# Third attention of a four-layer kernel: where the values of key blocks 2 and 3 are made

## The chip, the cores and the metric

The kernel runs on the 8 cores of one Trainium2 chip, one image per core, and the cores do not talk to each other. The metric is the device time in microseconds (us) of the slowest core. Engines: PE is TensorE (PEld its weight loads), DVE is VectorE, ACT is ScalarE, POOL is GpSimd, SP is SyncE.

## The reference, cut to what matters

Each core holds one image of 64 channels and 64x64 = 4096 pixels and takes it through four layers: an attention with quantised activations, an attention on distances, two binary convolutions, and a third attention. The change is in the third one:

```python
f = jnp.einsum('kc,bcn->bkn', wq, xf)      # 8 rows
g = jnp.einsum('kc,bcn->bkn', wk, xf)      # 8 rows
h = jnp.einsum('oc,bcn->bon', wv, xf)      # the values, 64 rows
scores = jnp.einsum('bkn,bkm->bnm', f, g)
beta = jax.nn.softmax(scores, axis=1)
o = jnp.einsum('bcn,bnm->bcm', h, beta)
out = gamma[0] * o + xf
```

## The kernel before

**Tiling.** The 4096 columns are cut into 4 blocks of 1024 (`BLOCKS`) and the keys into 32 chunks of 128 (`CHUNKS`). A layer's loop has 128 steps, one for each chunk of each block. A step of the third attention: PE makes a chunk's scores for the block's 1024 queries (`score`, L1079, two matmuls into a ring of three PSUM banks), ACT takes their exponential (L917, two instructions) into one of 6 buffers `probs`, and two steps later PE multiplies the chunk's values with them (`weigh`, L1132, four matmuls, into the bank `ps_o`). The softmax's denominators come from sums of `probs`: most chunks are added on POOL (`pool_part_of_sums`, L708), some by accumulating DMAs that POOL issues (`queue_part_of_sums`, L726 and L728), a few on PE (`add_up`, L1145).

**Maxima.** Before a block's scores can be made, the maximum of its scores must be known. For blocks 1 to 3 this runs beside the steps of the block before: PE makes scores (L1225), DVE reduces them (L1296). At the block's end DVE reduces the columns to one (`own_maxima`, L1414), POOL splits the result into two float16 parts (L685, L667, L669), PE lays it out as rows (L988), DVE adds them to the queries (L1421). For block 0 there is no block before, so the maxima stand alone ahead of the loop, in four slots of eight pairs each (`wide_maximum`): PE makes a difference (L1200) and a plain score tile (L1208), ACT takes the difference's positive part (`find_excess`, L868), DVE adds and reduces (L1291). A pair uses two banks of a ring of three bank pairs, so PE can begin a pair's plain tile only when DVE is done with the pair three before it.

**Values.** A step "v" of block j is done by `transposed_values` on PE (L980: eight matmuls of 128x128 in float32, into one PSUM bank) and by `take_values` on ACT (L787: one copy of 128x512 into `values`). `weigh` waits for the values of key block j only at chunk 8j of block 0.

**Slots.** The program is one list of slots. Each engine goes through the slots in order and does in each what is laid out for it. `m = MIDDLE_WORK` is the first slot of the convolutions, the loop of the third attention begins at `START[3] = m + 26`. On PE a slot runs: score, rows, first maximum, weigh, other maxima, tasks. On ACT: exponentials, then the tasks of the slot before, then the excesses of the maxima. The maxima of block 0 are laid out in slots m+17 to m+20; the own maxima in m+22, the rows in m+23.

The banks that the values steps use are `SPARE` (`ps_d`), which the denominators also use, and `SUMS` (`ps_o`), which `weigh` fills from its first step on. Before, values of key blocks 0 and 1 are laid out in slots m+16 and m+17, those of 2 and 3 in slots 2 and 5 of the loop.

Of the kernel before, what the change touches and what calls it, by code (L numbers as in the profile page):

```python
# [150 lines left out]
SPARE, MAX_BANK, SUMS = 4, 5, 7  # L151
# [3 lines left out]
START = {0: 12}  # L155
# [51 lines left out]
def lay(slot, *task):  # L207
    TASKS[slot].append(task)
# [12 lines left out]
def lay_out_wide_maxima(L, slots):  # L221

    for keys, slot in enumerate(slots):
        MAXIMA[slot] += [(L, 0, keys * QCHUNKS + qc) for qc in range(QCHUNKS)]
# [16 lines left out]
def lay_out_maxima(L):  # L241

    for j in range(BLOCKS):
        start = START[L] + (j - 1) * CHUNKS
        end = start + LAST_MAXIMA[L] + 1 if j else START[L] - 4
        rows = start + 30 if j else end + 1
        OWN[end], ROWS_OF_MAXIMA[rows], SHIFT[rows if L == 3 and j else rows + 1] = (L, j), (L, j), (L, j)
        if j:
            for n, lo, hi in maxima_by_slot(L, j):
                MAXIMA[start + n] += [(L, j, i) for i in range(lo, hi)]  # L250


def lay_out_rest(L):

    for slot, j in ((2, 2), (5, 3)):
        lay(START[L] + slot, "v", L, j, None, SPARE)


def lay_out_layer_1():

    for j in range(BLOCKS):
        e = START[0] + (j + 1) * CHUNKS
        close = j == BLOCKS - 1
        if close:
            zq, wp, xq, qk, own = 2, 6, 7, 12, 17
            banks = (MAX_BANK, SPARE, MAX_BANK, MAX_BANK + 1, MAX_BANK, MAX_BANK + 1)
            values_at, rows_at = (13, 14), (20, 21)
        else:
            zq, wp, xq, qk, own = (3, 8, 9, 15, 27) if j < BLOCKS - 2 else (3, 10, 11, 19, 29)
            banks = (SPARE,) * 6  # L270
            values_at, rows_at = ((18, 21), (31, 34)) if j < BLOCKS - 2 else ((22, 25), (33, 36))
        lay(e + zq, "zq", j)
        lay(e + wp, "wp", j, banks[0])
        lay(e + xq, "xq", j)
        lay(e + qk, "qk", 1, j, banks[1])
        for t in range(2):
            lay(e + values_at[t], "v", 1, j, t, banks[2 + t])
            lay(e + values_at[t] + 2, "square", j, t)
            lay(e + values_at[t] + 2, "norms", j, t)
            lay(e + rows_at[t], "rows", j, t, banks[4 + t])  # L280
        lay(e + own, "own", j)
    lay(START[1] + 48, "conv_prep", 0)
    lay(START[1] + 56, "conv_prep", 1)


def lay_out_middle():

    m = MIDDLE_WORK
    for slot, count in WARM:
        lay(m + slot, "warm", count)  # L290
    for j in range(BLOCKS):
        lay(m + j, "mix", j, j)
        lay(m + j, "sign", 0, j)
        lay(m + j + 1, "below", 0, j)
    for i in range(2):
        for j in range(BLOCKS):
            s = m + 3 + 5 * i + j
            lay(s, "conv", i, j, j)
            lay(s + 1, "bend", i, j)
            lay(s + 2, "join", i, j)  # L300
            if i == 0:
                lay(s + 2, "sign", 1, j)
                lay(s + 3, "below", 1, j)
    lay(m + 7, "warm", 12)
    lay(m + 11, "warm", 8)
    for slot, j, bank in ((12, 0, SPARE), (13, 1, SUMS), (14, 2, SPARE), (15, 3, SUMS)):
        lay(m + slot, "tiles", j, bank)
        if j == 0:
            lay(m + slot, "turned")
    lay(m + 16, "v", 3, 0, None, SPARE)  # L310
    lay(m + 17, "v", 3, 1, None, SUMS)
    lay_out_wide_maxima(3, (m + 17, m + 18, m + 19, m + 20))


lay_out_start()
lay_out_maxima(0)
lay_out_layer_1()
lay_out_middle()
lay_out_maxima(3)
lay_out_rest(3)  # L320

# [1366 lines left out]
```

## Time and profile before

| | |
|---|---|
| median of 3 runs | 819.76 us (819.09 to 877.15) |
| profiled execution, its own time | 818.13 us |
| span of its slowest core (core 4) | 816.2 us |
| spans of the 8 cores | 816.0, 814.2, 815.9, 815.0, 816.2, 813.2, 814.7, 813.0 us |
| mean granted clock of the cores | 0.987 to 0.991 |

A span reaches from a core's first to its last instruction; the time has 1.9 us more around it. The three attentions and the convolutions follow each other; the third attention's first maxima begin near 569 us of core 4's span, its loop near 594 us.

### The profile page before, as it was taken

How to read it: one execution, taken by the hardware profiler on the slowest of the kernel's cores; microseconds unless marked ns; L12 is line 12 of the kernel's file. 1: busy time of each engine (PE TensorE's matmuls, PEld its weight loads, DVE VectorE, ACT ScalarE, POOL GpSimd, SP SyncE). 2: the span in 40 equal slices, each digit the busy share in tenths (PEclk: the TensorE clock that was granted, in tenths of full speed). 3: DMA queues.
4: the chain of work that ended last, by engine and by line, in shares of the span. 5: the costliest groups of instructions: out<-in, count | busy, mean ns of one | idle time of the engine just before them, and what ended most of it. 6: DMA issues, size and time to landing. Idle time of an engine off the chain costs nothing.

```text
span 816.2 us, 13133 instructions; the slowest of 8 cores (813.0 to 816.2 us)
## 1 busy us (share of the span) xinstructions
PE 758.0 (93%) x4931; PEld 223.1 (27%) x4931; DVE 504.7 (62%) x742; ACT 596.8 (73%) x849; POOL 610.2 (75%) x420
## 2 busy tenths in 40 slices
PE   5889999999989889999999999988899989989997
PEld 2243333333333313221122221253232222222222
DVE  7779878877736665059340030188969879788362
ACT  1566665675687699999999999546857657657683
POOL 8708889779769776879889899642069788788595
PEclk9999999999999999999999999999979999999999
DMA  5104835836810000000000000000008638358242
GB/s 140 38 23 107 163 76 129 173 73 133 166 32 8 14 1 21 1 1 0 1 1 1 0 1 1 1 1 1 1 26 167 117 101 157 67 135 161 53 84 46
DMA packets 17632, 49.46 MB, mean 61 GB/s; under 512 B 3104, under 2 KB 5792, under 8 KB 17568
## 3 DMA queue, kind: packets, MB, share of 16 engines
q0 software_dynamic: 11520, 41.95, 24.9%
q1 hardware_dynamic: 6048, 6.67, 3.0%
q8 instruction: 39, 0.64, 0.3%
q14 instruction: 25, 0.20, 0.1%
HBM read 2.86 MB, written 1.05 MB: 5 GB/s over the span
## 4 chain that ended last, share of the span: by engine, by line
PE 58%; issue 12%; DVE 11%; ACT 9%; POOL 8%; DMA 1%; SPq 0%; ACTq 0%; DVEq 0%; POOLq 0%
PE ps_o L1132 20%; PE ps_s L1079 11%; PE ps_o L1108 9%; PE ps_m L1225 6%; POOL sum_p L708 6%; ACT probs L892 4%; PE ps_s L1225 3%; PE ps_d L1145 3%; ACT sim L912 2%; DVE sim L1291 2%; ACT probs L917 1%; DVE padded L557 1%; DVE maxes L1296 1%; PE ps_d L980 1%; PE ps_d L1176 1%
## 5 line engine op out<-in xcount | busy, mean ns | idle before, releaser
L708 POOL TENSOR_TENSOR sum_p<-sum_p,probs 128x1024 f32<-128x1024 f32 x171 | 428.3, 2505 | 36.8 <-ACT probs L917 17.7
L917 ACT ACTIVATE probs<-ps_s 128x512 f32<-128x512 f32 x512 | 276.9, 596 | 134.5 <-PE ps_s L1079 127.3
L1132 PE MATMUL ps_o<-probs,values 128*64 128x512 f32 x1024 | 279.1, 624 | 13.9 <-ACT probs L892 9.6
L1296 DVE TENSOR_REDUCE maxes<-ps_m 128x1 f32<-128x512 f32 x252 | 167.4, 685 | 30.9 <-PE ps_m L1225 27.5
L1079 PE MATMUL ps_s<-q,k 128*128 128x512 f16 x512 | 155.5, 384 | 4.5 <-ACT probs L917 2.9
L912 ACT ACTIVATE sim<-ps_s 128x1024 f32<-128x1024 f32 x128 | 130.1, 1094 | 7.3 <-PE ps_s L1079 7.2
L892 ACT ACTIVATE probs<-sim 128x2048 f32<-128x2048 f32 x64 | 126.8, 1982 | 2.0 <-POOL sum_p L708 1.9
L1296 DVE TENSOR_REDUCE maxes<-ps_s 128x1 f32<-128x512 f32 x132 | 90.7, 687 | 24.9 <-PE ps_s L1225 15.9
L1225 PE MATMUL ps_m<-k,q 96*128 96x512 f16 (+1 forms) x252 | 86.9, 394 | 3.3 <-DVE maxes L1296 2.8
L1108 PE MATMUL ps_o<-probs,values 128*32 128x256 f32 x1024 | 82.3, 393 | 0.3 <-ACT unnorm L787 0.3
L617 DVE COPY unnorm<-ps_o 128x512 f32<-128x512 f32 x4 | 2.8, 692 | 127.6 <-PE ps_d L1145 83.5
L1132 PEld LDWEIGHTS ps_o<-probs,values 128*64 128x64 f32 x1024 | 51.4, 135 | 101.2 <-issue 56.7
L728 POOL DMA_DIRECT2D sum_v<-probs x67 | 64.6, 972 | 16.1 <-ACT probs L917 12.9
L1079 PEld LDWEIGHTS ps_s<-q,k 128*128 128x128 f16 x512 | 36.9, 97 | 119.6 <-issue 44.0
L1548 DVE TENSOR_TENSOR sum_v<-sum_v,probs 128x1024 f32<-128x1024 f32 x26 | 51.1, 1964 | 24.5 <-ACT probs L917 15.8
L708 POOL TENSOR_TENSOR sum_p<-probs 128x1024 f32<-128x1024 f32 x12 | 29.3, 2445 | 49.3 <-ACT probs L917 34.2
L1079 PE MATMUL ps_s<-k,q 32*128 32x512 f16 x256 | 52.0, 395 | 1.2 <-ACT probs L917 1.2
L1225 PE MATMUL ps_s<-k,q 96*128 96x512 f16 (+1 forms) x132 | 51.6, 391 | 0.8 <-DVE maxes L1296 0.6
L1225 PEld LDWEIGHTS ps_m<-k,q 96*128 96x128 f16 (+1 forms) x252 | 20.9, 94 | 75.5 <-DVE maxes L1296 66.3
L685 POOL TENSOR_SCALAR own<-own 128x8 f32<-128x8 f32 x8 | 3.7, 466 | 48.2 <-DVE own L1414 48.2
L1108 PEld LDWEIGHTS ps_o<-probs,values 128*32 128x32 f32 x1024 | 20.3, 108 | 52.4 <-issue 38.7
L1291 DVE CUSTOM_DVE_ANT_0 sim<-ps_s,sim 128x512 f32<-128x512 f32 x44 | 29.0, 688 | 8.9 <-ACT sim L868 8.3
(222 smaller groups left out, 732.0 us busy)
## 6 DMA issues: line engine op xcount, KB each, us to landing
sum_v<-probs POOLq DMA_DIRECT2D x80, 512.0 KB, 4.6
xin<-in_x SPq DMA_DIRECT2D x4, 256.0 KB, 7.6
out<-x SPq DMA_DIRECT2D x4, 256.0 KB, 3.4
q<-high SPq DMA_DIRECT2D x28, 32.0 KB, 1.9
k<-high SPq DMA_DIRECT2D x28, 32.0 KB, 1.9
x<-in_convn SPq DMA_DIRECT2D x1, 576.0 KB, 8.6
q<-low SPq DMA_DIRECT2D x14, 32.0 KB, 2.1
k<-low SPq DMA_DIRECT2D x14, 32.0 KB, 2.4
```

The lines of the kernel that those rows point to most:

```text
L708: tt(total[:, :], other, probs_of(L, g), ALU.add).then_inc(pool_sum[L], 1)
L728: pool.dma_start(total, probs_of(L, g), accum_op=ALU.add).then_inc(queue_sum[L][chain], 16)
L892: act.activation(probs[:, to:to + 2, :], sim[:, at:at + 2, :], ACT.Exp).then_inc(probs_ready[1], 1)
L912: act.activation(sim[:, g % 4, :], s_tile(g), ACT.Exp).then_inc(sim_ready, 1)
L917: act.activation(probs_of(L, g)[:, bank(t)], landing(score_bank(L, g, t)), ACT.Exp)\
L1079: mm = pe.matmul(ps_s[:, at, :], keys, queries, start=True, stop=True)
L1108: mm = pe.matmul(ps_o[D * a:D * (a + 1), col:col + width], left, right[:, a * width:(a + 1) * width], start=(c == 0 and n == 0), stop=(las ...
L1132: mm = pe.matmul(ps_o[half(t), :], values[L][:, c, :], probs_of(L, g)[:, bank(t)], start=(c == 0), stop=(c == CHUNKS - 1))
L1225: pe.matmul(landing(at), left, right, start=True, stop=True).then_inc(max_ready[L], 1)
L1291: dve.tensor_tensor_reduce(excess(i), landing(pair_banks(i)[0]), excess(i), 1.0, LEAST, ALU.add, ALU.max, maxes[:, at:at + 1]).then_inc(ma ...
L1296: dve.tensor_reduce(maxes[:, at:at + 1], landing(max_bank(L, i)), AX.X, ALU.max).then_inc(max_taken[L], 1)
L1548: tt(total, other, probs_of(L, g), ALU.add).then_inc(vector_sum[L], 1)
```

## The change

The values of key blocks 2 and 3 are laid out in slots m+18 and m+19, beside the maxima of block 0, and no longer in slots 2 and 5 of the loop. Their banks are `SPARE` and `SUMS` where both used `SPARE`. The instructions stay the same in kind and number. `lay_out_rest` goes, as nothing is left in it.

```diff
-def lay_out_rest(L):
-
-    for slot, j in ((2, 2), (5, 3)):
-        lay(START[L] + slot, "v", L, j, None, SPARE)
...
     lay(m + 16, "v", 3, 0, None, SPARE)
     lay(m + 17, "v", 3, 1, None, SUMS)
+    lay(m + 18, "v", 3, 2, None, SPARE)
+    lay(m + 19, "v", 3, 3, None, SUMS)
     lay_out_wide_maxima(3, (m + 17, m + 18, m + 19, m + 20))
...
 lay_out_maxima(3)
-lay_out_rest(3)
```

## Rows read from the trace of the kernel before

**Rows 1.** Page, part 1: busy time and instructions of each engine.

```profile
PE 758.0 (93%) x4931; PEld 223.1 (27%) x4931; DVE 504.7 (62%) x742; ACT 596.8 (73%) x849; POOL 610.2 (75%) x420
```

**Rows 2.** Chain that ended last, core 4: start us, length us, what.

```profile
600.60 1.91 PE ps_d L980 x8
...
606.83 1.09 PE ps_d L980 x8
...
643.15 0.70 DVE maxes L1296
643.94 0.41 PE ps_m L988 x8
```

**Rows 3.** Timeline, core 4, first maxima: start, length, engine, line.

```profile
574.58 1.05 PE L980 MATMUL ps_o<-wall,x 128*128 128x128 f32 x8
574.82 0.69 DVE L1291 CUSTOM_DVE_ANT_0 sim<-ps_s,sim 128x512 f32<-128x512 f32 x1
575.43 0.69 DVE L1291 CUSTOM_DVE_ANT_0 sim<-ps_s,sim 128x512 f32<-128x512 f32 x1
575.67 0.60 ACT L787 ACTIVATE values<-ps_o 128x512 f32<-128x512 f32 x1 [0.69 <-PE ps_o L980]
...
576.89 0.69 DVE L1291 CUSTOM_DVE_ANT_0 sim<-ps_m,sim 128x512 f32<-128x512 f32 x1 [0.77 <-ACT sim L868]
...
583.79 1.21 ACT L868 ACTIVATE sim<-ps_s 128x512 f32<-128x512 f32 x2
```

**Rows 4.** Timeline, core 4, end of the first maxima and loop start.

```profile
592.91 0.62 PE L988 MATMUL ps_m<-ident,own_parts 128*32 128x128 f16 x8 [2.65 <-POOL own_parts L669]
...
600.53 1.98 PE L980 MATMUL ps_d<-wall,x 128*128 128x128 f32 x8
...
602.44 0.39 PE L1079 MATMUL ps_s<-k,q 32*128 32x512 f16 x2
...
602.94 1.08 ACT L917 ACTIVATE probs<-ps_s 128x512 f32<-128x512 f32 x2 [4.16 <-PE ps_s L1079]
...
603.77 0.39 PE L1079 MATMUL ps_s<-k,q 32*128 32x512 f16 x2
...
603.91 0.60 ACT L787 ACTIVATE values<-ps_d 128x512 f32<-128x512 f32 x1
...
607.85 0.39 PE L1079 MATMUL ps_s<-k,q 32*128 32x512 f16 x2
```

**Rows 5.** Timeline of POOL, core 4, first block of the loop.

```profile
599.92 2.36 POOL L708 TENSOR_TENSOR sum_p<-sum_p,probs 128x1024 f32<-128x1024 f32 x1
604.17 4.79 POOL L708 TENSOR_TENSOR sum_p<-sum_p,probs 128x1024 f32<-128x1024 f32 x2 [1.89 <-ACT probs L917]
...
609.59 2.35 POOL L708 TENSOR_TENSOR sum_p<-sum_p,probs 128x1024 f32<-128x1024 f32 x1
...
642.12 0.81 POOL L685 TENSOR_SCALAR own<-own 128x8 f32<-128x8 f32 x1
...
643.29 0.23 POOL L669 TENSOR_TENSOR own_parts<-own,own_parts 128x8 f16<-128x8 f32 x1
```

**Rows 6.** Windows, core 4: PE, PEld, DVE, ACT, POOL busy, clock, DMA, GB/s.

```profile
602.00:604.00 2.00, 2.00 (x14) 0.70 (x13) 0.69 (x1) 1.06 (x3) 0.27 (x1) 0.93 0.00 0
```

**Rows 7.** Windows, core 0, same columns.

```profile
600.00:602.00 2.00, 2.00 (x17) 0.84 (x15) 0.69 (x1) 0.90 (x2) 0.92 (x1) 0.99 0.00 0
```

**Rows 8.** Windows, core 3, same columns.

```profile
604.00:606.00 2.00, 2.00 (x12) 0.30 (x8) 1.44 (x3) 1.24 (x3) 1.88 (x2) 0.82 0.00 0
```

**Rows 9.** Timeline, core 0: rows ahead of blocks 0 and 1.

```profile
591.77 0.41 PE L988 MATMUL ps_m<-ident,own_parts 128*32 128x128 f16 x8 [2.64 <-POOL own_parts L669]
...
642.11 0.41 PE L988 MATMUL ps_m<-ident,own_parts 128*32 128x128 f16 x8 [0.82 <-DVE maxes L1296]
```

**Rows 10.** Timeline, core 3: rows ahead of blocks 0 and 1.

```profile
591.03 0.62 PE L988 MATMUL ps_m<-ident,own_parts 128*32 128x128 f16 x8 [2.64 <-POOL own_parts L669]
...
644.00 0.41 PE L988 MATMUL ps_m<-ident,own_parts 128*32 128x128 f16 x8 [0.82 <-DVE maxes L1296]
```

## The prediction

> **What bounds the kernel now.** I read the page's busy times first. The reader is to see that PE is busy for 93% of the span and that POOL and ACT, the next two, are at 75% and 73% [rows 1]. A share says nothing of a single stage, so I then followed the chain of waits through the two stages that the change touches: the first maxima of the third attention (about 570 to 592 us on core 4, the slowest core) and the first block of its loop (about 594 to 644 us).
>
> In the loop's first block the chain runs nearly all the time on PE. Both values steps that the change takes away lie on it: 1.91 us for block 2 and 1.09 us for block 3 [rows 2]. They are the same eight matmuls. The first ran at the lower of the two clock levels (1.2 GHz), the second at the upper one (2.4 GHz). The clock of core 4 is back at full at about 602.3 us: the window 602 to 604 has a mean granted clock of 0.93, so 0.28 us of its 2 us were at half [rows 6].
>
> In the first maxima the bound is DVE. The reader is to see its instructions start 0.61 us apart (574.82, 575.43), and that this rhythm breaks once, at a values step [rows 3]. ACT is close behind it: two of its excesses take 1.21 us, so 0.61 us for each pair [rows 3]. PE has more room there, as it waits for banks that DVE frees.
>
> **The change part by part.** It moves 16 matmuls and two ACT copies. No DMA is moved, nothing on POOL, DVE or SP, and no wait is added that is not already there for blocks 0 and 1.
>
> *Added: two values steps in the first maxima.* The step that stands there now, of key block 1, shows the price. PE spends 1.05 us on it (start 574.58), ACT waits 0.69 us for it and then copies for 0.60 us, and behind that copy on ACT's queue stands the next excess, for which DVE waits [rows 3]. DVE started at 575.43 and would have gone on at 575.43 + 0.61 = 576.04; it went on at 576.89. That is 0.85 us lost. DVE has no slack to win it back in (its own pitch is what sets the pace), so the loss stays until the own maxima. The two new steps stand in the same place of the next two slots: after eight pairs on PE, ahead of the next eight excesses on ACT, with the same ring of bank pairs. Their landing banks are free by then: the copies out of them are a slot old. So I take 2 x 0.85 = 1.70 us. Bounds: if ACT's copy alone counted, 2 x 0.60 = 1.2 us; if PE's matmuls and the copy came one after the other with nothing beside them, 2 x (1.05 + 0.60) = 3.3 us. I take 1.70, as it is the same step in the same queue order. Behind it the drain of the maxima, the own maxima, POOL's split and the rows follow unchanged, only later.
>
> *Removed: the step of block 2 in the loop.* Its 1.91 us are at half clock, from 600.53 to the scores at 602.44 [rows 4]. What comes into that place is the loop's next step. If the clock rises at the same moment as before, that next work runs at half clock for as long as the removed matmuls did, and half of it, 0.96 us, is won. If the rise came with the amount of work done, the full 1.91 us are won. The traces of three cores speak for the moment and not for the amount: the same program has its rise at about 600.0 us on core 0 (0.99 in the window 600 to 602), at 602.3 us on core 4 and at 604.7 us on core 3 (0.82 in the window 604 to 606) [rows 6 to 8], while their loops begin within 2 us of each other (rows of block 0 at 591.77, 592.91 and 591.03) [rows 4, 9, 10]. I take 0.96 us and keep 1.91 us as the other end.
>
> The Trainium skill, "TensorE: Matmul & The Clock Gate", Part 1, says the same against this change: the warm-up budget is a time and not a number of matmuls, so matmuls taken out of a slow stretch are replaced by others that run slowly. By that rule the term is 0.96 us; by the chain's row alone it would be 1.91 us.
>
> *Removed: the step of block 3 in the loop.* At full clock, 1.09 us on the chain [rows 2], up to the scores at 607.85 [rows 4]. The two copies on ACT (0.60 us, for example at 603.91) stand between exponentials. ACT had idled for 4.16 us ahead of the pair of exponentials before that copy, and scores come 1.33 us apart (602.44, 603.77) against 1.08 us of exponentials [rows 4], so I cost the copies at nothing; if that room were not there, they would be worth up to 2 x 0.60 = 1.2 us more.
>
> *What is late next: POOL.* Its sums in this block run nearly without a break, and two facts bound what it gives. The pair of sums at 604.17 waited 1.89 us for the exponentials of chunk 3, and POOL was free at 599.92 + 2.36 = 602.28 [rows 5]. Without the step of block 2 those scores start at about 600.5 instead of 602.44, at half clock, so their exponentials are done near 602.3, and POOL starts near 602.4: 1.8 us earlier, all that it can give. The step of block 3 brings POOL nothing, since it goes from the sum at 604.17 to the one at 609.59 on its own pace: 4.79 us of sums and the issue of a DMA. From 604.17 to the own maxima at 642.12 are 37.95 us of POOL's queue; 1.8 us earlier there means that the split parts are ready 1.8 us earlier, at 643.29 + 0.23 - 1.8 = 641.7 [rows 5]. PE laid out the rows at 643.94, after DVE's last reading [rows 2], so it had 0.42 us to spare over POOL. PE can then come up to 1.8 + 0.42 = 2.2 us earlier before it waits for POOL. My sum asks for 0.96 + 1.09 = 2.05 us. It just fits; anything above 2.2 us would be swallowed there.
>
> *Sum.* +1.70 - 0.96 - 1.09 = -0.35 us. The profiled execution took 818.13 us; the same edit on it gives 817.8. The median of the runs shown is 819.76, 1.6 us above the profiled one, and the prediction is made against the median: 819.76 - 0.35 = 819.4 us.
>
> **The rivals.**
>
> *The loop gives more.* The rise of the clock moves with the work, and the copies on ACT turn out to have been felt. Then PE wins 1.91 + 1.09 = 3.00 us and with the copies 4.2 us, cut to 2.2 us by POOL if the working above holds, uncut if POOL's queue has hidden waits for exponentials that shrink too. For it: both steps are on the chain in full length. Against: the three cores, and POOL's queue. Time: 1.70 - 3.00 = -1.3, 818.5 us, and -2.5, 817.3 us, at the far end.
>
> *Slower: the clock of the loop's start comes back later.* Everything behind the maxima shifts 1.70 us later, against a clock whose rise is not tied to the loop's start: it comes 8.3 us after the rows of block 0 on core 0, 9.4 us on core 4 and 13.7 us on core 3. Between the rows of blocks 0 and 1 lie 50.34 us on core 0, 51.03 us on core 4 and 52.97 us on core 3 [rows 2, 4, 9, 10]. If the slowest core lands on the case of core 3, the block costs 1.94 us more: -0.35 + 1.94 = +1.6, 821.4 us. It decides from the point where the rise comes more than about 0.7 us later than now, as 0.7 us at half clock costs the 0.35 us of the forecast gain. Against: the metric is the slowest of eight cores, which already holds most of the bad luck, and core 3, with the latest rise, was not the slowest (815.0 us against 816.2). The other way the same spread gives up to 0.69 us, the case of core 0: 818.7 us. I add that a tail of about 1 us to either side comes from how the cores' later stages fall; the cores' spans differ by 3.2 us in one execution (813.0 to 816.2).
>
> *Slower: the loop gives less than the maxima lose.* If POOL or DVE paces the block already, the step of block 3 wins nothing and the sum is 1.70 - 0.96 = +0.74, 820.5 us. For it: POOL's queue is unbroken exactly where that step stands. Against: the chain runs over PE, and PE has 0.42 us over POOL at the rows.
>
> *The maxima absorb the steps.* If PE's room let the eight matmuls pass unseen, only the copies would count, 1.2 us, and the sum is 1.2 - 2.05 = -0.85, 818.9 us. Against: the break of the rhythm at the step that is there now.
>
> That the change does not do what it says I do not weigh: the steps are in the list of slots or not, and nothing else decides where they run.
>
> **How the numbers follow.** The forecast (-0.35, with -1.0 to +0.4 around it) 0.45; the loop gives more 0.13; the maxima absorb 0.07; the loop gives less 0.17; the clock comes back later 0.18. The likeliest time is 819.4 us. The range takes in the far end of the first rival and the later clock with some of its tail: 817.2 to 822.0 us. A change of 2% would be 16 us, which is about what a measurement of this kernel can tell from no change; all cases lie within 3 us. So within 2% is 0.98, and 0.01 is left for either side.
>
> **What the profile of the changed kernel would show.** The first maxima: three breaks in DVE's rhythm, each of 0.77 us idle before L1291 and released by ACT, and from the first start of L1291 to the own maxima 1.70 us more than now. The loop: no L980 after 594 us, the scores of chunks 3 and 6 in a row with no gap of a values step, the distance from the rows of block 0 to those of block 1 on core 4 shorter than 51.03 us by 2.05, to 49.0 us, if the rise of the clock stands as far behind the rows as now. POOL: the idle time before the third sum shorter by 1.8 us, and no idle time there from then on. If the rows of block 1 wait for POOL's split (L669) instead of DVE's L1296, the gain was cut there. The prediction is wrong if a break in the maxima is far from 0.85 us, if the block is shortened by less than 1.7 or more than 2.4 us at the same clock, or if the idle stretch ahead of the rows of block 0 (2.65 us [rows 4]) changes.

## The result and the profile after

The changed kernel takes 0.9976 of the time of the kernel before (95% interval 0.9967 to 0.9985), 2.0 us less (1.2 to 2.7): medians of 818.46 and 820.38 us over 22 runs each. A second set, run beside three other kernels, gave 0.9976 again (0.9964 to 0.9987). Ratios here compare the fast runs alone; 3 of the 22 before and 2 of the 22 after took 853 to 891 us at a lower clock. The prediction had 0.35 us less. So the sign is right and the time lies in the stated range, but the interval of the gain (1.2 to 2.7 us) leaves out both the 0.35 us and the whole band from -1.0 to +0.4 us around it, and 1.6 us of gain are to be explained.

The stages are read best from the distances between the same instruction on each core, since these leave out where a core happened to stand before. The first maxima and the loop start of core 4 of the changed kernel, with the rows laid out ahead of blocks 0 and 1 (L983 here, L988 before), in the timeline (start, length, engine, line):

```profile
568.62 0.68 DVE L1286 CUSTOM_DVE_ANT_0 sim<-ps_s,sim 128x512 f32<-128x512 f32 x1
...
579.59 0.60 ACT L782 ACTIVATE values<-ps_d 128x512 f32<-128x512 f32 x1 [0.69 <-PE ps_d L975]
580.81 0.69 DVE L1286 CUSTOM_DVE_ANT_0 sim<-ps_s,sim 128x512 f32<-128x512 f32 x1 [0.77 <-ACT sim L863]
...
585.33 0.60 ACT L782 ACTIVATE values<-ps_o 128x512 f32<-128x512 f32 x1 [0.69 <-PE ps_o L975]
586.56 0.69 DVE L1286 CUSTOM_DVE_ANT_0 sim<-ps_s,sim 128x512 f32<-128x512 f32 x1 [0.77 <-ACT sim L863]
...
591.57 0.19 DVE L1409 TENSOR_REDUCE own<-maxes 128x8 f32<-128x32 f32 x1
...
592.79 0.41 PE L983 MATMUL ps_m<-ident,own_parts 128*32 128x128 f16 x8 [2.64 <-POOL own_parts L664]
...
641.59 0.41 PE L983 MATMUL ps_m<-ident,own_parts 128*32 128x128 f16 x8 [0.82 <-DVE maxes L1291]
```

Both added steps show the pattern of [rows 3]: ACT idles 0.69 us for PE, copies for 0.60 us, and DVE idles 0.77 us until ACT's next excess. From the first DVE instruction (568.62) to the own maxima (591.57) are 22.95 us; before it was 21.23 us, and both are the same on every core to 0.02 us. That is +1.72 us for two steps, where 1.70 was predicted. The idle stretch ahead of the rows of block 0 is 2.64 us, as before (2.65).

Block 0, from the rows at 592.79 to those at 641.59, takes 48.80 us. Before it took 51.03 us on this core [rows 2, 4], but there the clock came back 9.4 us behind the rows and here 10.9 us behind them. On cores with the same return of the clock (10.5 to 11.6 us) the kernel before took 51.76 us (7 cores of three executions) and the changed one 48.85 (7 of two): 2.9 us less, where the prediction had 2.05 and named more than 2.4 us at the same clock as a sign of being wrong.

The missing part shows where a slot ends. Core 4 before: the last maximum of slot 2 (L1225) starts alone at 600.00, the values step follows at 600.53, and the next scores stand behind it, at 602.44 [rows 4].

```profile
600.00 0.60 PE L1225 MATMUL ps_m<-k,q 32*128 32x512 f16 x1
```

Core 4 after, the same place, with no step between:

```profile
599.68 0.60 PE L1220 MATMUL ps_m<-k,q 32*128 32x512 f16 x1
599.68 0.61 PE L1074 MATMUL ps_s<-k,q 32*128 32x512 f16 x2
599.69 0.60 PE L1220 MATMUL ps_s<-k,q 32*128 32x512 f16 x1
600.22 1.98 PE L1127 MATMUL ps_o<-probs,values 128*64 128x512 f32 x4
...
602.13 0.61 PE L1074 MATMUL ps_s<-k,q 32*128 32x512 f16 x2
...
604.17 0.39 PE L1074 MATMUL ps_s<-k,q 32*128 32x512 f16 x2
...
605.50 0.39 PE L1074 MATMUL ps_s<-k,q 32*128 32x512 f16 x2
```

The maximum and both scores now start at the same time, 599.68, and the next weighing at 600.22. All four have operands of 32 rows (32*128, 32x512) and run side by side. So a values step at the end of a slot had cost its eight matmuls and also the maximum that could no longer hide under the scores: 0.53 us at half clock (600.00 to 600.53). At full clock it was 0.32 us, as the step in slot 5 shows on core 4 before:

```profile
606.44 0.38 PE L1225 MATMUL ps_m<-k,q 32*128 32x512 f16 x1
606.76 1.16 PE L980 MATMUL ps_d<-wall,x 128*128 128x128 f32 x8
```

From the maximum at 606.44 to the scores at 607.85 [rows 4] are 1.41 us: that is the step's price at full clock. For the step at half clock the price follows from the loop's pace. One slot takes 2.45 us at half clock (scores at 599.68 and 602.13 above) and 1.33 us at full (604.17 and 605.50), so time taken out of the half-clock stretch gives back 1.33/2.45 = 0.54 of itself: 0.54 x (0.53 + 1.91) = 1.3 us, as an estimate from these rows. On 17 of the 24 cores before, the eight matmuls ran at half clock to their end and took 2.01 us up to the scores; with these it is 1.4 us.

The other half of the picture is core 6, the slowest of this execution, where the clock was back 7.9 us behind the rows:

```profile
595.08 0.41 PE L983 MATMUL ps_m<-ident,own_parts 128*32 128x128 f16 x8 [2.65 <-POOL own_parts L664]
...
644.48 0.41 PE L983 MATMUL ps_m<-ident,own_parts 128*32 128x128 f16 x8 [1.40 <-POOL own_parts L664]
```

Block 0 takes 49.40 us there, more than on core 4 although the half-clock stretch was shorter (6.8 against 10.2 us). Its chain:

```profile
610.90 0.32 PE ps_s L1220
611.37 0.61 ACT probs L912
...
626.29 7.24 DMA sum_v<-probs
...
642.75 0.98 POOL own L680
644.48 0.41 PE ps_m L983 x8
```

From 612 us on, the chain runs mostly over POOL and its DMAs, ends in POOL's own maxima, and PE waits for POOL's split (L664) and no longer for DVE (1.40 us). ACT waits for buffers that DMA sums still read (waits, 596 to 645 us: total, times, longest):

```profile
ACT probs L912 <- DMA sum_v<-probs: 3.0, 2, 2.0
POOL sum_v L723 <- DMA sum_v<-probs: 1.7, 3, 0.8
```

POOL itself waits 1.7 us there for its own DMA sums, and on core 4 not at all. Why these sums land late where the clock is early is not shown.

So with the values steps out of the loop two paces lie close together. Where the clock is late, PE sets 48.8 to 49.0 us; where it is early, POOL's queue sets 48.9 to 49.5 us. The kernel before followed its clock: 50.3 us at a return after 8.3 us, 51.0 at 9 to 10, 51.8 at 11, 52.9 at 13.5. A straight line through its 24 cores (46.70 us plus 0.455 us for each us of the return) meets every one to 0.13 us; below, "against the line" means the difference from it at a core's own return of the clock. The changed kernel stays between 48.8 and 49.5 us on all 16 cores. Against the line its gain is 1.4 us on average at returns of 7.9 to 8.6 us, 1.9 us at 9.5 and 2.9 us at 10.9 to 11.3. A return at 13.6 us did not occur in it.

The late clock itself: before, the half-clock stretch lasted 13.6 us on 8 cores of 24. Here is one, core 7 of a repeat (windows: busy times, then granted clock, DMA share, GB/s):

```profile
590.00:610.00 20.00, 18.57 (x83) 6.15 (x83) 11.55 (x19) 8.80 (x17) 11.12 (x9) 0.66 0.07 26
665.00:680.00 15.00, 13.37 (x59) 2.58 (x57) 11.65 (x17) 7.62 (x15) 11.50 (x7) 0.77 0.65 147
```

And core 4 of the changed kernel, the same windows:

```profile
590.00:610.00 20.00, 16.44 (x80) 3.56 (x79) 15.17 (x29) 9.83 (x19) 13.23 (x10) 0.74 0.07 27
665.00:680.00 15.00, 13.36 (x75) 2.92 (x73) 13.21 (x21) 8.97 (x17) 11.45 (x9) 0.89 0.75 150
```

No stretch of the changed kernel lasted more than 10.2 us on 16 cores. The second window of each shows another fall, inside block 1 (25.5 and 27.0 us behind its rows), of which more below.

### The profile page after: what moved, and what is told of

Its sections match the earlier page's. It is cut to its first block, busy times and chain, and to the rows that moved or that the text cites. A ratio compares the mean times of both kernels' runs of the same rounds, so it can differ in the third digit from the quotient of the medians.

```text
span 817.1 us, 13133 instructions; the slowest of 8 cores (813.8 to 817.1 us)
## 1 busy us (share of the span) xinstructions
PE 755.8 (92%) x4931; PEld 222.6 (27%) x4931; DVE 504.3 (62%) x742; ACT 596.1 (73%) x849; POOL 610.2 (75%) x420
## 3 DMA queue, kind: packets, MB, share of 16 engines
q0 software_dynamic: 11520, 41.95, 24.9%
## 4 chain that ended last, share of the span: by engine, by line
PE 55%; issue 13%; DVE 10%; ACT 9%; POOL 9%; DMA 2%; SPq 0%; ACTq 0%; DVEq 0%; POOLq 0%
PE ps_o L1127 17%; PE ps_s L1074 11%; PE ps_o L1103 9%; POOL sum_p L703 7%; PE ps_m L1220 5%; ACT probs L887 4%; PE ps_d L1140 3%; PE ps_s L1220 3%; ACT sim L907 2%; DVE sim L1286 2%; DMA sum_v<-probs 2%; ACT probs L912 2%; DVE padded L552 1%; PE ps_m L939 1%; POOL sum_v L723 1%
## 5 line engine op out<-in xcount | busy, mean ns | idle before, releaser
L1291 DVE TENSOR_REDUCE maxes<-ps_s 128x1 f32<-128x512 f32 x132 | 90.6, 687 | 22.6 <-PE ps_s L1220 13.5
```

Source lines behind the costliest of these rows:

```text
L1291: dve.tensor_reduce(maxes[:, at:at + 1], landing(max_bank(L, i)), AX.X, ALU.max).then_inc(max_taken[L], 1)
```

## The experiments

Distances are means over the eight cores of a profile unless said otherwise: "maxima" is from the first DVE instruction of the first maxima to the own maxima, "block 0" from the rows ahead of block 0 to those ahead of block 1. Before: 21.23 and 51.83 us (24 cores). After: 22.95 and 48.98 us (16 cores).

**1. Only block 2 moved.**

```diff
     lay(m + 17, "v", 3, 1, None, SUMS)
+    lay(m + 18, "v", 3, 2, None, SPARE)
...
-    for slot, j in ((2, 2), (5, 3)):
+    for slot, j in ((5, 3),):
```

> Only the values of key block 2 go to the first maxima (slot m+18); block 3 stays in slot 5 of the loop. Theory A (each values step in the loop costs its matmuls and, because it stands between a slot's last maximum and the next slot's scores, which otherwise run side by side on different rows of the array, one maximum more; then the clock takes back half of what is won at half clock): the first maxima take 21.23 + 0.86 = 22.1 us from the first DVE reduction to the own maxima, and the distance from the rows of block 0 to those of block 1, at a rise of the clock near 11 us behind the rows, is about 1.5 us less than 51.8, so 50.3 us. Rival B (the prediction's sizes, matmuls alone): 22.1 us and 50.8 us. Rival C (nothing of the sort, the extra gain came from the clock only): 22.1 us, and the distance follows the rise alone. In time: -0.7 us under A, 0 under B.

Measured: 0.9965 (0.9952 to 0.9978). Maxima 22.09 us, +0.86 for one step. Block 0 with a return of the clock at 9 to 10 us: 49.63 us against 51.04 before, 1.4 less; at 10.6 us, core 6:

```profile
592.73 0.41 PE L989 MATMUL ps_m<-ident,own_parts 128*32 128x128 f16 x8 [2.64 <-POOL own_parts L670]
...
642.79 0.41 PE L989 MATMUL ps_m<-ident,own_parts 128*32 128x128 f16 x8 [0.82 <-DVE maxes L1297]
```

50.06 us, 1.5 us less against the line, and over the 16 cores of this kernel's two profiles (returns of 8.4 to 10.6 us) the gain against the line is 1.3 to 1.6 us, 1.4 on average. Theory A's 1.5 holds and B's 1.0 does not, nor does C, as the distance is shorter at the same return. It agrees with the 1.3 to 1.4 us worked out from the rows above, so nothing is left over for the copy on ACT. The kernel is faster than the changed one, which the last part of this section explains.

**2. Slot 5 emptied, slot 2 kept.**

```diff
     lay(m + 17, "v", 3, 1, None, SUMS)
+    lay(m + 19, "v", 3, 2, None, SUMS)
...
-    for slot, j in ((2, 2), (5, 3)):
+    for slot, j in ((2, 3),):
```

> One values step (key block 2) stands in slot m+19 of the first maxima, the other (key block 3) in slot 2 of the loop, none in slot 5, so this is the other half: the full-clock step of the loop is gone. Theory A: first maxima 22.1 us; the distance between the rows of blocks 0 and 1 is 1.4 us less than before at the same rise of the clock, 1.09 us for the matmuls and 0.28 us for the broken overlap, so about 50.4 us where before it was 51.8. Rival B (matmuls alone, 1.09): 50.7 us. Rival D (POOL paces the block, so a step taken out at full clock brings nothing): 51.8 us. In time: -0.5 us under A, -0.2 under B, +0.9 under D.

Measured: 0.9999 (0.9986 to 1.0012). Maxima 22.08 us. Block 0 did not get shorter at all: at a return of the clock at 9 to 10 us it takes 51.46 us, where before it took 51.04. Both A and B miss, D is nearest and even it expected no loss. Core 0:

```profile
593.08 0.62 PE L989 MATMUL ps_m<-ident,own_parts 128*32 128x128 f16 x8 [2.64 <-POOL own_parts L670]
...
644.62 0.41 PE L989 MATMUL ps_m<-ident,own_parts 128*32 128x128 f16 x8 [1.38 <-POOL own_parts L670]
```

```profile
612.86 1.09 ACT probs L918 x2
...
626.26 7.44 DMA sum_v<-probs
...
642.90 0.99 POOL own L686
644.62 0.41 PE ps_m L989 x8
```

PE comes earlier, but POOL does not: its third sum starts 11.2 us behind the rows here and 11.3 us on core 4 before [rows 4, 5]. ACT waits for buffers held by a DMA sum (7.44 us on the chain), and the rows wait 1.38 us for POOL. POOL waits 1.9 us for its own DMA sums, against 0.7 us on core 4 before; why they land later, and with that the loss of 0.4 us, is not shown. The step of block 3 in slot 5 had been hidden beside POOL's queue. It became worth something only together with the other one. That this is because POOL can then start chunk 3 earlier is how I read it; no run shows it alone.

**3. Both steps left in the loop, ahead of the slot's later maxima on PE.**

```diff
+                in_loop = now and now[0] == 3
+                for t in TASKS[slot]:
+                    if in_loop:
+                        task(*t)
                 for of in MAXIMA[slot][1:]:
                     maximum(*of)
                 for t in TASKS[slot]:
-                    task(*t)
+                    if not in_loop:
+                        task(*t)
```

> The kernel before, with both values steps left in slots 2 and 5 of the loop, but on PE ahead of the slot's later maxima and not behind them, so that the last maximum and the next slot's scores stand next to each other again. Theory A: each step costs less by one maximum's own time, about 0.3 us at full clock and 0.5 at half clock, and the distance between the rows of blocks 0 and 1 falls by about 0.6 us at the same rise of the clock (51.8 to 51.2 us); the first maxima stay at 21.23 us. Rival B: no change of either, 51.8 us, or longer if DVE now gets its maxima later. In time: -0.5 us under A, 0 under B.

Measured: 0.9960 (0.9946 to 0.9974). Maxima 21.23 us. Block 0 at a return of 9 to 10 us (6 cores of its two profiles): 50.50 against 51.04, 0.54 less; against the line 0.6 us less on average at 8.0, at 9 to 10 and at 10.1 to 11.0 us. Core 2:

```profile
592.33 0.62 PE L988 MATMUL ps_m<-ident,own_parts 128*32 128x128 f16 x8 [2.64 <-POOL own_parts L669]
599.42 2.08 PE L980 MATMUL ps_d<-wall,x 128*128 128x128 f32 x8
601.43 0.57 PE L1225 MATMUL ps_m<-k,q 32*128 32x512 f16 x1
601.43 0.57 PE L1079 MATMUL ps_s<-k,q 32*128 32x512 f16 x2
601.44 0.56 PE L1225 MATMUL ps_s<-k,q 32*128 32x512 f16 x1
601.93 1.08 PE L1132 MATMUL ps_o<-probs,values 128*64 128x512 f32 x4
```

The values step now follows the weighing at 599.42, and behind it the maximum and the scores start together (601.43). No instruction is saved; the order alone gives 0.6 us in block 0, which is theory A's broken overlap: 0.54 x 0.53 = 0.29 us in slot 2 and 0.32 us in slot 5. The whole kernel gained more than that, 3.3 us, since block 1 was shorter too (experiments 11 and 12).

**4. Both steps behind the last pair of the first maxima.**

```diff
-    lay(m + 18, "v", 3, 2, None, SPARE)
-    lay(m + 19, "v", 3, 3, None, SUMS)
+    lay(m + 21, "v", 3, 2, None, SPARE)
+    lay(m + 21, "v", 3, 3, None, SUMS)
```

> The changed kernel, but the values of key blocks 2 and 3 are laid out in slot m+21, behind the last pair of the first maxima, where PE waits for the drain of the maxima, the own maxima and POOL's split (2.65 us without work). My theory (the steps in the first maxima cost 0.85 us each because DVE waits for the excess behind ACT's copy): the first maxima fall back to 21.23 us, the rows of block 0 still come 1.22 us behind the own maxima, and the loop keeps its gain (48.8 to 49.5 us between the rows of blocks 0 and 1): 1.7 us faster than the changed kernel, 3.5 us faster than before. Rival: PE's two steps (2.1 us) do not fit and delay the rows of block 0, by up to 1 us. Second rival, the clock: PE is without work for under 1 us instead of 2.65 us, and the half-clock stretch at the start of the loop is shorter or gone; the block then still takes 48.8 us or more if POOL sets its pace.

Measured: 0.9943 (0.9926 to 0.9959). Maxima 21.23 us, block 0 48.78 us. Core 0:

```profile
589.78 1.05 PE L975 MATMUL ps_d<-wall,x 128*128 128x128 f32 x8
590.67 1.06 PE L975 MATMUL ps_o<-wall,x 128*128 128x128 f32 x8
590.87 0.60 ACT L782 ACTIVATE values<-ps_d 128x512 f32<-128x512 f32 x1 [0.69 <-PE ps_d L975]
...
591.36 0.19 DVE L1409 TENSOR_REDUCE own<-maxes 128x8 f32<-128x32 f32 x1
...
592.59 0.41 PE L983 MATMUL ps_m<-ident,own_parts 128*32 128x128 f16 x8 [0.86 <-POOL own_parts L664]
...
640.94 0.41 PE L983 MATMUL ps_m<-ident,own_parts 128*32 128x128 f16 x8 [0.84 <-DVE maxes L1291]
```

The steps run from 589.78 to 591.73 while DVE drains the maxima, the rows still come 1.23 us behind the own maxima, and PE waits 0.86 us where it waited 2.65. Both the cost in the maxima and the cost in the loop are gone. The rival of a delayed block 0 falls. The second rival holds in part: the half-clock stretch is 3.4 or 6.8 us long, and block 0 is on the mean only 0.2 us shorter than in the changed kernel.

**5. Block 1's step out of the maxima too.**

```diff
-    lay(m + 17, "v", 3, 1, None, SUMS)
-    lay(m + 18, "v", 3, 2, None, SPARE)
-    lay(m + 19, "v", 3, 3, None, SUMS)
+    lay(m + 21, "v", 3, 1, None, SUMS)
+    lay(m + 21, "v", 3, 2, None, SPARE)
+    lay(m + 24, "v", 3, 3, None, SUMS)
```

> As the run before, and the values of key block 1 too: blocks 1 and 2 in slot m+21, block 3 in slot m+24 behind the rows of block 0, ahead of the loop. My theory: no values step is left in the first maxima, so they take 21.23 - 0.85 = 20.4 us; the step behind the rows runs while DVE adds the shift (0.7 us), and costs 0.3 us at full clock or 1.2 us at half clock of what is won. Time 0 to 0.6 us less than the run before. Rival: the step behind the rows costs more than the 0.85 us won, and this kernel is slower than the run before by up to 1 us.

Measured: 0.9941 (0.9925 to 0.9956), no different from the run before. Maxima 20.37 us, 0.86 less: the third step priced alike. Block 0 49.51 us, 0.7 more. On core 1 the clock did not fall at the loop's start (windows, then ACT's waits in 596 to 645 us):

```profile
588.00:590.00 2.00, 1.14 (x16) 0.88 (x14) 0.53 (x3) 1.08 (x2) 0.65 (x3) 1.00 0.00 0
...
594.00:604.00 10.00, 9.70 (x57) 2.27 (x57) 9.79 (x17) 6.89 (x13) 9.73 (x5) 1.00 0.01 2
```

```profile
ACT probs L912 <- PE ps_s L1074: 9.8, 20, 2.4
ACT probs L912 <- DMA sum_v<-probs: 6.9, 5, 2.1
```

Even so its block 0 took 49.53 us. ACT waited 6.9 us for DMA sums. With the clock at full from the rows on, POOL and its DMAs are the bound. The distance here also holds the step of block 3, which now stands behind the rows; how the 0.7 us divide between the two is not shown.

**6. The gap filled with matmuls on constants, on top of the change.**

```diff
     lay(m + 19, "v", 3, 3, None, SUMS)
+    lay(m + 21, "warm", 12, SPARE)
```

> The changed kernel with 12 matmuls of 128x512 on constant data added in slot m+21 (2.6 us at full clock, into a bank that nobody reads), so PE has work while it waits for the rows of block 0. It prices the half-clock stretch. Theory P (POOL sets the pace of the block once the clock is early, as cores 2 and 6 of the changed kernel show with 49.4 us): the granted clock stays at 1.00 or comes back earlier, and the distance between the rows of blocks 0 and 1 does not fall under 48.8 us, so the time stays within 0.5 us of the changed kernel. Rival Q (PE alone is the bound and the half-clock stretch costs what its matmuls lose): the block takes 46 to 47 us and the time falls by 2 to 3 us.

Measured: 0.9990 (0.9976 to 1.0004). The half-clock stretch shrank to 3.4 us on every core, and block 0 still took 49.09 us (48.64 to 49.62): theory P, and rival Q's 46 to 47 us do not occur. The whole kernel did not get faster. The clock fell again on all eight cores: on six within 1 us of the rows of block 1, which wait 1.7 to 1.8 us for POOL here, for 6.8 us in one piece or in two (block 1 of 56.8 to 57.0 us), and on two only some 27 us behind them, for 3.4 us (55.4 us).

**7. The changed kernel again.**

> The changed kernel once more, beside the three above on the same chip, for the spread of its clock over another eight cores. Expected: first maxima 22.94 us on every core; rows of block 0 to rows of block 1 between 48.8 and 49.5 us, near 48.8 us where the clock rises 10.9 us behind the rows and near 49.4 us, paced by POOL, where it rises 8 us behind them; time 0.24% under the kernel before.

Measured: 0.9976 (0.9964 to 0.9987). Maxima 22.95 us, block 0 48.96 us (48.87 to 49.12). As expected.

**8. One sum off POOL, on top of experiment 4.**

```diff
-                 3: [[16, 29, 30, 31]] * (BLOCKS - 1) + [[27, 29, 30, 31]]}
+                 3: [[4, 16, 29, 30, 31]] + [[16, 29, 30, 31]] * (BLOCKS - 2) + [[27, 29, 30, 31]]}
```

> The kernel with both values steps in slot m+21, and in block 0 the sum of chunk 4 is made by PE (four matmuls, 0.57 us on the chain) and no longer by POOL (2.4 us). Theory: once the values steps are out of the loop, POOL's queue with its DMAs paces block 0, on which ACT waits. Then taking 2.4 us off POOL and putting 0.57 us on PE ends ACT's waits for the DMA sums, and the distance between the rows of blocks 0 and 1 falls from 48.3 to 49.4 us to about 47.8 to 48.6 us, by up to 1 us on the cores with an early clock and less on the others. Rival: PE is the bound everywhere and the block grows by 0.57 us.

Measured: 0.9968 (0.9955 to 0.9980), slower than experiment 4. Waits on core 1:

```profile
ACT probs L912 <- PE ps_s L1074: 14.1, 26, 2.2
POOL sum_v L723 <- DMA sum_v<-probs: 1.8, 2, 1.1
ACT probs L912 <- DMA sum_v<-probs: 0.5, 1, 0.5
```

ACT waits for one DMA sum, 0.5 us; on the core of experiment 4 with the same return of the clock (core 5) it was 0.9 us. So the waits shrink, but they were not ended, as the theory had it, and the rows still wait for POOL. The block took 48.34 us only on this core, with the clock back at 7.7 us (0.5 less than the like core of experiment 4), and 49.7 us at 10.7 to 11.1 us (48.5 there at 10.5): 1.2 us more, twice the four matmuls and more than the rival's 0.57. Theory and rival each have the direction right on some cores, and neither the size on the others. In block 0 PE can't take this sum for nothing; no other engine was tried.

**9 and 10. The kernel before, twice.**

> The kernel before once more, for the spread of its clock and of the stages over another eight cores. Expected: first maxima 21.23 us on every core; rows of block 0 to rows of block 1 near 51.0 us where the clock rises 9.5 us behind the rows and up to 53 us where it rises 13.6 us behind them; block 1 either 53.9 or 55.4 us, block 2 either 53.5 or 54.8 us, by whether the clock falls at its start.

> The same kernel a third time, for the same reason and with the same numbers. If the falls of the clock at the starts of blocks 1 and 2 belong to the kernel, the same cores or the same number of them show it; if they belong to the execution, the number changes from one to the next.

Measured: 821.23 and 821.34 us. Maxima 21.23 us; block 0 50.9 to 52.9 us, by the clock as expected. The clock fell inside block 1 on 5 and on 4 cores (6 in the first profile). The expectations put these falls at the starts of blocks 1 and 2; the traces have them 25.4 to 27.1 us behind the rows of block 1, just behind a wait of PE for DVE that every one of these kernels has at that place. Core 0 of the first profile, whose rows of block 1 stand at 642.11 [rows 9], has it at 666.99, and its clock fell at 668.4 us:

```profile
666.99 0.39 PE L1225 MATMUL ps_m<-k,q 32*128 32x512 f16 x1 [1.39 <-DVE maxes L1296]
```

And a case that I had not named appeared: block 1 of 57.0 us, on three cores. The slowest core of both executions (spans of 819.4 us) was one of these.

**11 and 12. Experiments 3 and 1 again, for the falls of the clock.**

> The kernel with the values steps ahead of the slot's later maxima once more. In its first execution the clock fell at the start of block 1 on none of eight cores, where the kernel before has it on 16 of 24. If these falls hang on the kernel's own timing, none or one of eight cores shows it again, and block 1 takes 53.9 us on the others; if they hang on the execution, about five of eight show 55.4 us.

> The kernel with only the values of block 2 moved once more, for the same question: none of eight cores had the fall at block 1 in its first execution. Kernel's timing: none or one again. Execution: about five of eight.

Measured: falls in block 1 on one core of eight and on none. With the first executions that is 1 of 16 for experiment 3 and 0 of 16 for experiment 1, against 15 of 24 before (not 16, as the expectation has it), 8 of 16 after and 8 of 8 in experiment 2. So how many cores have the fall hangs on the kernel, and a fall costs 1.5 us (55.4 against 53.9). Over 100 cores of all kernels but the one with filler matmuls (four cores of experiment 5 had no fall at the loop's start and are left out), what sets the two cases apart is the distance from the clock's return to the rows of block 1: from 39.5 to 41.2 us the fall came on 1 core of 53, at shorter or longer distances on 45 of 47. The bounds were read from these same cores, so this describes them and was not tested on others. From 3 us behind the rows of block 1 up to that place, PE's waits over 0.4 us are the same on all but one of them, the 1.4 us wait 24.9 us behind the rows of block 1 among them. Experiment 1 is faster than the changed kernel because of this and of its 0.86 us, against 0.5 us that it loses in block 0: block 1 took 53.86 us on the mean of 16 cores there, 54.63 after and 55.01 before.

## Why the prediction was right, and where it was off

The time was right by its range, 818.46 us in 817.2 to 822.0, and the case held likeliest was not the one that came. A gain of 2.0 us lies where the first rival stood (-1.3 to -2.5 us), which had a chance of 0.13, and of that rival's reasons one half holds: POOL's queue had hidden waits for exponentials. The rise of the clock did not move with the work, and the copies on ACT were not felt. By its own sign the prediction was wrong on block 0, which got shorter by 2.9 us at a late clock and by 1.3 us at an early one, both outside 1.7 to 2.4. That the sign came out right is in part luck: with an early clock the block gained 1.3 us against the 1.7 us that the maxima lost, and only the cores with a later clock, which the prediction had held as the rival that costs, made up for it.

*The first maxima.* Right: 2 x 0.85 predicted, 1.72 us measured. The same step stood in the same queue order, and the row of it carried over unchanged.

*The step of block 2, 0.96 us.* This term was mis-sized. Alone it brings 1.4 us. The reasoning that work taken out of a half-clock stretch gives back about half of its time stands: the share is 0.54 by the loop's own pace, so the matmuls are worth 1.0 us (0.54 x 1.91), and the full 1.91 + 0.53 us would be far more than was seen. But the step was more than its matmuls: it kept a maximum from running under the scores, another 0.3 us. The row that shows it, the scores beside a maximum in other slots, was in the trace before. I read the length on the chain as the whole price.

*The step of block 3, 1.09 us.* The step failed as the prediction put it, a term of its own. Alone it is worth nothing (-0.4 us). Beside the other one it is worth 1.4 us against the line with a late clock (1.4 us without slot 2's step, 2.9 us without both), which is its price of 1.41 us on PE, and under 0.1 us with an early one (49.11 to 49.08). The third rival had that POOL paces the block; it was right for the early clock. The two terms are no sum.

*POOL's cap of 2.2 us.* Right in kind and bound to one clock. At a return of 9.5 us the block got shorter by 1.9 us (51.04 to 49.12, one core), with an early one by 1.3, and there the rows wait for POOL, the sign that was named. With a later clock the cap is not there, since POOL itself had waited for exponentials once more before (0.61 us ahead of its fifth sum on core 7, with the return at 11.1 us, and 1.65 us on core 3, at 13.7), and the block lost 2.9 us.

*The clock.* I had it as a rival that costs, and it gave: the 13.6 us stretches (8 of 24 cores) and the 57.0 us blocks (3 of 24) of the kernel before did not occur after (16 cores). On the means of the cores the stages add up to +1.72 - 2.85 - 0.38 (block 1) - 0.03 (block 2) = -1.5 us; the spans fell by 1.5 us too, from 815.6 to 814.1. Measured on the slowest core: -2.0 (-1.2 to -2.7). The missing 0.5 us lies inside the interval and has the sign that the loss of the worst cases would give, which is argued and not shown.

The Trainium skill's rule, "TensorE: Matmul & The Clock Gate", Part 1, that the warm-up is a time and not a number of matmuls, stood beside the 0.96 us for the step of block 2. The traces agree that the stretch isn't a count of matmuls: one step is worth about 1.4 us at every return of the clock from 8.4 to 10.6 us, where a rise tied to the work would have given back all of 1.91 + 0.53 us. But neither is it one time here: before the change it lasted 6.8, 10.2 or 13.6 us on cores with the same work. Why the long ones went away stays open.

## What to carry to other kernels

Before a step is moved beside a stage with a saturated engine, look for the stage's own waiting time: the same two steps cost 1.7 us beside the maxima and nothing just behind the last of them, where PE waits for a drain (0.9943 instead of 0.9976). The price of a step in an engine's queue is its length plus what it separates, so look at which two neighbours ran side by side. And when two engines pace a loop within 2%, single savings do not add: take them out one at a time and together.

## What was not expected of the hardware

Behind a wait of PE of fixed place and length (1.4 us, 24.9 us behind the rows of block 1), TensorE's clock fell or stayed up by how far block 1 stood from the clock's last return, which earlier edits shift: 1 of 53 cores against 45 of 47. An edit of 1 us in one block can thus move another block by 1.5 us. Filling an idle stretch with matmuls shortened the half-clock stretch to 3.4 us on all cores and gained nothing: POOL paced block 0, and on six of eight cores the clock fell again at the start of block 1.
